# Splitting all expert weights into fp16 halves in the first six steps of a graph-attention and mixture-of-experts kernel

**Profiler page.** One profiled execution on the slowest core, in us unless ns is written; L12 is line 12 of the kernel. 1 busy time (PEld: TensorE's weight loads), 2 busy tenths in 40 slices (PEclk: granted clock), 3 DMA queues, 4 the chain that ended last, 5 costly groups with the idle time before them and its releaser, 6 DMA issues. The chain is left out here.

```text
span 996.6 us, 28509 instructions
## 1 busy us (share of the span) xinstructions
PE 876.3 (88%) x6798; PEld 770.2 (77%) x6799; DVE 701.1 (70%) x2326; ACT 553.4 (56%) x1179; POOL 522.6 (52%) x437
## 2 busy tenths in 40 slices
PE   3777888788888885299999999999999999999994
PEld 3666776677777764188888888888888888888884
DVE  4677899999999986356666666666666666666663
ACT  3566776666777763045555555555555555555552
POOL 5455887888788867514443334443334433334433
PEclk9898898888988986599999999999999999999998
DMA  5512455444433333534455544545544555544553
GB/s 202 170 53 102 167 158 177 165 150 143 137 137 138 118 116 123 182 50 66 65 68 69 74 64 64 66 67 69 74 64 64 66 67 71 72 64 64 68 67 37
DMA packets 137968, 98.04 MB, mean 98 GB/s; under 512 B 101136, under 2 KB 123984, under 8 KB 137808
## 3 DMA queue, kind: packets, MB, share of 16 engines
q1 hardware_dynamic: 110928, 61.75, 23.9%
q0 software_dynamic: 26592, 35.67, 21.4%
q10 hardware_dynamic: 416, 0.26, 0.1%
HBM read 32.33 MB, written 46.70 MB: 79 GB/s over the span
## 5 line engine op out<-in xcount | busy, mean ns | idle before, releaser
L572 POOL DMA_INDIRECT out_dram<-ys,tok x142 | 221.2, 1558 | 354.7 <-DVE ys L1245 319.6
L745 PE MATMUL bank<-xsT,w1h 128*128 128x256 f16 x2272 | 342.6, 274 | 16.4 <-DMA xsT<-expert_rows 16.4
L745 PEld LDWEIGHTS bank<-xsT,w1h 128*128 x2272 | 223.0, 98 | 42.8 <-issue 16.4
L904 ACT ACTIVATE sil<-bank,b1T 128x256 f32<-128x256 f32 x284 | 134.7, 474 | 209.8 <-PE bank L745 180.9
L1213 DVE SCALAR_TENSOR_TENSOR act<-bank,b1S,sil 128x256 f32<-128x256 f32 x284 | 137.2, 484 | 145.6 <-ACT sil L904 140.3
L745 PE MATMUL bank<-xsT,w1l 128*128 128x256 f16 x1136 | 217.6, 273 | 0.0
L667 PE MATMUL bank<-hs,pT 128*128 128x257 f32 x512 | 150.0, 444 | 49.1 <-DVE zb L1079 47.8
L557 POOL DMA_INDIRECT expert_rows<-xn,slot x128 | 143.8, 1124 | 46.0 <-issue 38.3
L667 PEld LDWEIGHTS bank<-hs,pT 128*128 128x128 f32 x512 | 109.4, 223 | 69.0 <-issue 49.6
L758 PE MATMUL bank<-w2l,ah 128*128 x568 | 154.8, 273 | 0.0
L758 PE MATMUL bank<-w2h,ah 128*128 x568 | 154.8, 273 | 0.0
(11 more groups left out here) (129 smaller groups left out, 1183.2 us busy)
## 6 DMA issues: line engine op xcount, KB each, us to landing
xt<-in_x_dram SPq DMA_DIRECT2D x16, 512.0 KB, 5.5
wst<-in_L_ffn_W_dram SPq DMA_DIRECT2D x16, 512.0 KB, 5.7
xr<-in_x_dram SPq DMA_DIRECT2D x16, 512.0 KB, 3.3
out_dram<-xr SPq DMA_DIRECT2D x16, 512.0 KB, 3.9
wst<-in_L_ffn_W_dram SPq DMA_DIRECT2D x16, 256.0 KB, 6.9
expert_rows<-pad SPq DMA_DIRECT2D x9, 260.0 KB, 2.6
out_dram<-ys,tok POOLq DMA_INDIRECT x142, 3.9
expert_rows<-xn,slot POOLq DMA_INDIRECT x128, 3.3
```

The lines of the kernel that those rows point to most:

```text
L572: pool.indirect_dma_start(out=acc_d, out_offset=bass.IndirectOffsetOnAxis(ap=tok[s][:, j:j + 1], axis=0), in_=ys[s][:, j, :], in_offset=No ...
L745: i_ = pe.matmul(o, w[:, e * KC + k, f:f + P], xsT[s][:, h * KC + k, :], start=(n_ == 0), stop=(n_ == 3 * KC - 1))
L904: act_(sil[m % 2][:, :], bank[2 + m][:, 0:T], ACT.Silu, bias=b1T[:, bass.ds(e * MT + m, 1)], scale=1.0 / (SX * SW)).then_inc(sil_done, 1)
```

**Starting point.**

| what | value |
|---|---|
| time, median of 3 runs (range) | 998.64 us (998.51 to 998.83) |
| profiled execution: own time / span | 998.35 us / 996.6 us |
| busy over the span: PE, DVE, ACT, POOL | 876.3, 701.1, 553.4, 522.6 us |
| busy in 245 to 270 us: PE, DVE, ACT, POOL | 21.71, 22.93, 16.02, 19.92 us of 25 |
| busy in 30 to 60 us: PE, DVE, ACT, POOL | 20.84, 19.15, 19.13, 16.61 us of 30 |
| first expert matmul with w1l starts | 423.3 us |
| granted TensorE clock in 245 to 270 us | 0.84 |

**Task.**

```python
h = layernorm(x) @ W
e = leaky_relu(s1[:, :, None] + s2[:, None, :], 0.2) * adj      # s1 = h@a1, s2 = h@a2
x = x + elu(softmax(e, axis=2) @ h + beta * h)
y = layernorm(x)
top2 = top_k(y @ Wg + bg, 2); w = softmax(top2 values)
a, g = split(y @ W1[e] + b1[e])                                  # W1: (8, 256, 1024)
out = x + sum over the two experts of w * ((silu(a) * g) @ W2[e] + b2[e])   # W2: (8, 512, 256)
```

**Change tried.** All sixteen units are split in steps 0 to 5: four, three, three, three, two and one. A unit has one of five staging places: the old pair, or one of four places in the still unwritten ends of `w1h`, `w2h`, `w1l`, `w2l`, read as fp32. SyncE loads units ahead, as places come free. ScalarE writes the high halves as before, at up to four points of a step. VectorE takes the low halves over from GpSimd, with scale and subtraction in one operation. GpSimd keeps the other work in its order. The load of `b2b` moves to step 5 and gets its own semaphore. Most of the diff unrolls the loop over `t` in the steps of TensorE, ScalarE, VectorE and GpSimd into the same calls in the same order.

```diff
+        SPLIT = (0, 4, 7, 10, 13, 15, 16)
+        SLOT = (0, 1, 2, 3, 0, 1, 2, 3, 0, 1, 2, 3, 1, 3, 4, 4)
+        def staged(u):
+
+            if SLOT[u] == 4:
+                return wst1[:, :], wst2[:, :, :]
+            w1, w2 = ((w1h, w2h), (w1l, w2l))[SLOT[u] // 2]
+            c = NCH - 4 + 2 * (SLOT[u] % 2)
+            return (w1[:, c:c + 2, :].bitcast(F32).rearrange("p a f -> p (a f)"),
+                    w2[:, c * KC:(c + 2) * KC, :].bitcast(F32).rearrange("p (k a) f -> p k (a f)", k=KC))
...
             def more_constants():
 
+                load_weights(0)
                 for i in range(2):
                     sp.dma_start(adj_nat[i], adj_v[:, 2 * i:2 * i + 2, :]).then_inc(adj_in, 16)
+                for u in LOADS[0][1:]:
+                    load_weights(u)
...
+            def load_weights(u):
+
+                v = max([v for v in range(u) if SLOT[v] == SLOT[u]], default=-1)
+                wait(sp, wlo_done, 2 * (v + 1))
+                w1, w2 = staged(u)
+                sp.dma_start(w1, W1_v[u]).then_inc(w_in[SLOT[u]], 16)
+                sp.dma_start(w2, W2_v[u]).then_inc(w_in[SLOT[u]], 16)
+
+            LOADS = (0, 1, 2, 3, 14), (4, 5, 6), (7, 8, 9), (10, 11, 12), (13,), (15,)
...
+                    if isinstance(b, int) and 0 < b < len(LOADS):
+                        for u in LOADS[b]:
+                            load_weights(u)
...
-                    wait(sp, wlo_done, 2 * b)
-                    sp.dma_start(wst1[:, :], W1_v[b]).then_inc(w_in, 16)
-                    sp.dma_start(wst2[:, :, :], W2_v[b]).then_inc(w_in, 16)
...
-                    pool.wait_ge(whi_done, 2 * b + 2)
-                    pool.nop(nofuse=True)
-                    pool.tensor_scalar(wst1[:, :], wst1[:, :], SW, 1.0, ALU.mult, ALU.mult).then_inc(wsc_done, 1)
-                    pool.tensor_scalar(wst2[:, :, :], wst2[:, :, :], SW, 1.0, ALU.mult, ALU.mult).then_inc(wsc_done, 1)
...
-                    pool.tensor_tensor(w1l[:, b, :], wst1[:, :], w1h[:, b, :], ALU.subtract).then_inc(wlo_done, 1)
-                    pool.tensor_tensor(w2l[:, bass.ds(b * KC, KC), :], wst2[:, :, :], w2h[:, bass.ds(b * KC, KC), :], ALU.subtract).then_inc(wlo_done, 1)
...
+            def weights_high(u):
+
+                w1, w2 = staged(u)
+                sc.wait_ge(w_in[SLOT[u]], 32 * loads_until(u))
+                if u >= NCH - 4:
+
+                    sc.wait_ge(wlo_done, 2 * (u - 1 if u > NCH - 3 else u - 3))
                 sc.nop(nofuse=True)
-                act_(w1h[:, b, :], wst1[:, :], ACT.Copy, scale=SW).then_inc(whi_done, 1)
-                act_(w2h[:, bass.ds(b * KC, KC), :], wst2[:, :, :], ACT.Copy, scale=SW).then_inc(whi_done, 1)
+                act_(w1h[:, u, :], w1, ACT.Copy, scale=SW).then_inc(whi_done, 1)
+                act_(w2h[:, u * KC:(u + 1) * KC, :], w2, ACT.Copy, scale=SW).then_inc(whi_done, 1)
...
+            def weights_low(u):
+                w1, w2 = staged(u)
+                ve.wait_ge(whi_done, 2 * u + 2)
+                ve.nop(nofuse=True)
+                ve.scalar_tensor_tensor(w1l[:, u, :], w1, SW, w1h[:, u, :], ALU.mult, ALU.subtract).then_inc(wlo_done, 1)
+                ve.scalar_tensor_tensor(w2l[:, u * KC:(u + 1) * KC, :], w2, SW, w2h[:, u * KC:(u + 1) * KC, :], ALU.mult, ALU.subtract).then_inc(wlo_done, 1)
```

More of the change, by code:

```diff
@@ L220, in build_gat_moe @@
         xr_in = [sem(f"xr_in{i}") for i in range(2)]
-        w_in = sem("w_in")
+        w_in = [sem(f"w_in{i}") for i in range(5)]
+        b2_in = sem("b2_in")
         adj_in = sem("adj_in")
@@ L310, in build_gat_moe @@
         added = [sem(f"added{i}") for i in range(2)]
-        REST = 3 + NI
+        REST = 2 + NI
         adj_nat = [xr[i][:, :, :].rearrange("p n c -> p (n c)").rearrange("p (n j) -> p n j", j=N) for i in range(2)]
@@ L357, in added_before, with loads_until, weight_units @@
             return 16 * JT * ((t - s) // 2) if isinstance(t, int) else t * (8 * JT) - 8 * JT * s
+        SPLIT = (0, 4, 7, 10, 13, 15, 16)
+        SLOT = (0, 1, 2, 3, 0, 1, 2, 3, 0, 1, 2, 3, 1, 3, 4, 4)
+        assert SPLIT[-1] == len(SLOT) == NCH and MT == 2 * KC * KC
+        def staged(u):
[5 more added lines that the diff above has]
+                    w2[:, c * KC:(c + 2) * KC, :].bitcast(F32).rearrange("p (k a) f -> p k (a f)", k=KC))
+        def loads_until(u):
+            return SLOT[:u + 1].count(SLOT[u])
+        def weight_units(G):
+            if not G[0] or not isinstance(G[0][0], int):
+                return ()
+            b = 2 * G[0][0] + G[0][1]
+            return tuple(range(SPLIT[b], SPLIT[b + 1])) if b + 1 < len(SPLIT) else ()
         def late(G):
@@ L395, in step @@
                         sp.dma_start(xt[1 - s][:, :, :], x_v[b + 1]).then_inc(x_in[1 - s], 16)
-                    wait(sp, wlo_done, 2 * b)
-                    sp.dma_start(wst1[:, :], W1_v[b]).then_inc(w_in, 16)
-                    sp.dma_start(wst2[:, :, :], W2_v[b]).then_inc(w_in, 16)
                     if isinstance(b, int) and b == 0:
                         more_constants()
+                    if isinstance(b, int) and b == 5:
+                        sp.dma_start(b2b[:, :, :], b2.rearrange("e c -> (e c)").partition_broadcast(P)).then_inc(b2_in, 16)
                     if isinstance(b, int) and b == 1:
@@ L510, in step @@
                 if G[1]:
[L511 to L516, removed]
-                    pool.nop(nofuse=True)
-                    pool.tensor_scalar(zb[s][:, :, :], hs[s][:, :, 2:C + 2], betat[:, 0:1], -1.0, ALU.mult, ALU.add).then_inc(bh_done, 1)
-                if G[3]:
[L520 to L527, removed]
@@ L538, in step @@
[L538 to L542, removed]
-                    pool.tensor_tensor(w1l[:, b, :], wst1[:, :], w1h[:, b, :], ALU.subtract).then_inc(wlo_done, 1)
-                    pool.tensor_tensor(w2l[:, bass.ds(b * KC, KC), :], wst2[:, :, :], w2h[:, bass.ds(b * KC, KC), :], ALU.subtract).then_inc(wlo_done, 1)
-                if next_graph(G) and G[4]:
+                    scaled_h(*G[1])
@@ L546, in step @@
+                if G[3]:
+                    rstd2(*G[3])
+                if next_graph(G) and G[1]:
                     rstd1(*next_graph(G))
                 if G[4]:
[L548 to L559, removed]
+                    scatter(*G[4], 0)
@@ new lines, in step, with scaled_h, rstd2 @@
+                if G[4]:
+                    scatter(*G[4], 1)
+            def scaled_h(q, s):
+                b = 2 * q + s
+                pool.wait_ge(h_sb, NI * b + NI)
+                wait(pool, rl_done, b - 1)
+                wait(pool, ez_done, b - 1)
+                pool.nop(nofuse=True)
+                pool.tensor_scalar(zb[s][:, :, :], hs[s][:, :, 2:C + 2], betat[:, 0:1], -1.0, ALU.mult, ALU.add).then_inc(bh_done, 1)
+            def rstd2(q, s):
+                b = 2 * q + s
+                pool.wait_ge(ln2_mv, NI * b + NI)
+                pool.nop(nofuse=True)
+                pool.tensor_scalar(ve2[:, :], mv2[:, :, 1], EPS, 1.0 / (SX * SX), ALU.add, ALU.mult).then_inc(ve2_done, 1)
+                pool.wait_ge(ve2_done, b + 1)
+                wait(pool, xn2_done, NI * b)
+                pool.tensor_tensor(rs2[:, :], ve2[:, :], halfs[:, :], ALU.pow).then_inc(rs2_done, 1)
@@ new lines, in scatter @@
+            def scatter(q, s, k):
+                b = 2 * q + s
+                pool.wait_ge(slot_done, b + 1)
+                pool.wait_ge(lo_done, b + 1)
+                pool.wait_ge(ed_done, b + 1)
+                pool.nop(nofuse=True)
+                for n in range(NI):
+                    pool.indirect_dma_start(
+                        out=rows_d, out_offset=bass.IndirectOffsetOnAxis(ap=slot[s][:, k * NI + n:k * NI + n + 1], axis=0),
+                        in_=xn2[s][:, n, :], in_offset=None).then_inc(scattered[s], 16)
@@ L588, in step @@
             def step(G):
[L589 to L609, removed]
+                if m := tile_at(G, 0, 3):
+                    attend(*m)
+                if m := tile_at(G, 0, 2):
+                    transpose_p(*m)
+                if G[4]:
+                    gate(G[4])
+                if m := tile_at(G, 1, 3):
+                    attend(*m)
+                if m := tile_at(G, 1, 2):
+                    transpose_p(*m)
+                if G[4] and late(G):
+                    ranks(G[4], rank_ps[1])
+                if G[0]:
+                    transpose_x(G[0])
+                if G[4] and not late(G):
+                    ranks(G[4], rank_ps[0])
+                if m := tile_at(G, 2, 3):
+                    attend(*m)
+                if m := tile_at(G, 2, 2):
+                    transpose_p(*m)
+                if G[0]:
+                    project(G[0], 0)
+                if G[0]:
+                    project(G[0], 1)
+                if m := tile_at(G, 3, 3):
+                    attend(*m)
+                if m := tile_at(G, 3, 2):
+                    transpose_p(*m)
+                if G[0]:
```

(251 more changed lines are left out.)

10 lines of the change are left out of this document (removed).

**Outcome.** Change in run time: +2.8%.

The changed kernel takes 1027.14 us (median of 4 runs, 1023.3 to 1028.72), the kernel before 998.58 us beside it: 2.8% slower, ratio 1.0284 with a 95% interval of 1.0254 to 1.0314. The profiled execution took 1028.72 us itself, the longest of the four, with a span of 1027.0 us; so differences read from the two traces come to 30.4 us, where the medians differ by 28.6 us.

The account below looks back on a forecast made before the run. The prediction took VectorE to set the pace in the first 400 us, where the change acts. From 998.6 us it subtracted 21 us for later steps and added 5 us for the early part: near 983 us, range 974 to 993.

Parts of the forecast that it names:

- The early steps come out about even, the first one costs 3 us, 5 us in all: Early steps: steps 1 to 4 about even, the first step 3 us longer, 5 us lost for the early part.
- The forecast's 21 us for steps 1 to 4: Steps 1 to 4: VectorE's added work for the weight units, 21 us, against some 19 us given back.
- VectorE sets the pace: First 400 us: VectorE, busy 22.9 of 25 us in 245 to 270 us, bounds the steps; TensorE is busy 21.7.
- The stretches by GpSimd would go: Later steps: without GpSimd's weight subtractions, VectorE's leaky step saves 1.7 us, its count update up to 0.8 us more.
- 1.9 us less in each of 11 later steps, 21 us: Later steps: each of about 11 takes 1.9 us less, 21 us gained; TensorE's idle time allows no more.
- ScalarE's two copies: Later steps: ScalarE loses its two weight copies, 1.05 and about 0.6 us, ahead of the evictions.
- The first step: First step: four units, 7.6 us of VectorE, and loads crowding the start; cost put at 3 us.
- The early wait of 6.30 us for the staged weights would go: Early steps: VectorE's 6.30 us wait for ScalarE before one leaky step, behind the single staged weight unit, disappears.
- 19 us given back in steps 1 to 4: Steps 1 to 4: vanished waits and GpSimd stretches return some 19 us against 21 us of added VectorE work.
- The expert stage keeps its time: Expert stage, after the early and later steps: bound by TensorE, its time stays unchanged.
- The strongest way to the other side: Start loses 10 us behind four loads, early steps 8 more, later steps gain 11: about 1005 us; slower: 0.09.

**Why the prediction was wrong.**

It said 983 us, range 974 to 993, and gave slower a chance of 0.09; the kernel took 1027.14 us, 28.6 us more than the kernel before. Step by step the two traces are compared at one place, the start of VectorE's pass that makes the low halves of a graph's rows. By it the early steps lost 30.0 us by step 6, where the forecast had 5 us, and the ten steps from 6 to 16 gained 1.8 us, where it had 21 us.

- **The early steps come out about even, the first one costs 3 us, 5 us in all: wrong, and the larger miss.** Step 6 was reached 30.0 us later. I had priced the new work by its length, 1.9 us a unit, and not by where it stands. This is the main cause of the slower time: in steps 2 to 5 VectorE's first low half stands at the head of the step, ahead of the attended tile that TensorE waits for, and waits there 4.3, 4.9, 6.3 and 7.9 us for ScalarE's high half. With only the first unit of each step moved some 5 us later in VectorE's order the kernel took 1010.32 us: 17.2 of the 28.6 us were gone. (The forecast's 21 us for steps 1 to 4 also left out the one unit of step 5, 1.9 us.)
- **What bounds the late steps: wrong.** The step that failed was "VectorE sets the pace", read from its 22.9 busy of 25 us. The late steps are a loop: VectorE's work from the low halves of the rows to the second attended tile, then TensorE's attends, transposes and projections without a gap, then ScalarE's evictions. VectorE's other work has slack. With an unused VectorE operation of 1.22 us added to the changed kernel in each of ten steps, just ahead of VectorE's wait for ScalarE before the low halves, a step took 22.48 us, as without it, and the kernel 1025.71 us; with the same operation right behind the low halves a step took 1.21 us more and the kernel 1041.50 us.
- **The stretches by GpSimd would go: right.** The leaky step fell from 2.38 to 0.66 us and the count update from 0.99 to 0.16 us.
- **1.9 us less in each of 11 later steps, 21 us: wrong by a factor of ten.** From step 6 to 16 the gain was 1.8 us in all, 22.65 to 22.48 us a step (the 23.1 us of the forecast is one step and not their mean). The stretched operations lay beside TensorE's gapless piece; VectorE's wait for ScalarE grew from 1.25 to 3.56 us instead. ScalarE's two copies ran beside that piece too. With the low halves moved to VectorE alone, one unit a step, the late steps took 22.75 us, no less than before.
- **The first step.** The forecast had 7.6 us of VectorE work there, partly in idle time. The first leaky step came 11.8 us late (32.09 instead of 20.32 us). With the first unit of each step moved later, and only one unit in the first step beside the same early loads, it came at 20.14 us. So the further units in ScalarE's and VectorE's order held it: their work, and ScalarE's waits for their loads, of which the longest was 3.0 us. How much each of the two cost was not tried. Giving those units to later steps bought only 3.2 us more in the total, 1007.16 us, since steps 4 and 5 then held more.
- **The early wait of 6.30 us for the staged weights would go: right in kind.** With the low halves on VectorE and one unit a step, VectorE's waits for ScalarE ahead of leaky steps between 20 and 80 us fell from 14.5 to 6.2 us, step 4 was reached 8.2 us earlier, and the kernel took 993.62 us. The forecast's 19 us given back in steps 1 to 4 did not show: in the change the gain is covered by the new waits.
- **The expert stage keeps its time: right**, 573.9 us in both traces.
- **The strongest way to the other side** had the engines standing in order behind large loads, 10 us in the first step, and gave 1005 us. For the first step it was near: 11.8 us were lost there, in part by ScalarE's wait of 3.0 us for the second unit's load, ahead of the copy that TensorE's projections need. For the early steps behind it, it had 8 us and no cause; there VectorE waited for ScalarE's work, and even the wait of 7.9 us in step 5 had only 0.98 us of a late load in it. For the later steps it had 11 us of gain, and there were 1.8 us.

What stays open: of the last 11.4 us, with the first unit of each step moved later, 8.1 us are there at step 4 and 7.4 us at step 16. The other 4 us arise in the last steps, where two groups of eight matmuls ran at half clock (3.80 and 3.79 us, against 2.00 us in the kernel before). With one unit in the first step 6.3 us of the early part go, but 3.1 us come back in two steps; how the rest divides between the high halves on ScalarE, some 26 us of its work in six steps, and the low halves on VectorE, some 30 us, was not tried.

**What to carry to other kernels.**

The busy share names the fullest engine, which need not be the one that holds the loop: follow one step from wait to wait, and count a saving only where the engine has no wait behind it before the loop closes. Where engines run in order, work put into idle time costs its wait as well as its length: put it behind the operation that others wait for, and never ahead of it when its own input comes late. When work is concentrated in few steps, compare it with the slack of those steps at the place where it will stand.

**What the runs showed of the hardware.**

- A TensorE group that follows a wait can run at half clock. In the kernel before TensorE stands 2.7 us for the attended tile; in the next 3 us the granted clock is 0.50, the lower level, 1.2 GHz, and the group of eight takes 3.56 us. The same group at full clock takes 1.90 us. After the change the wait is 2.91 us and the group takes 3.44 us. So behind such a wait the group took 1.5 to 1.7 us longer than at full clock, which comes on top of the wait. In 120 to 145 us, the stretch with the wait of 7.02 us, the granted clock is 0.66 on average, and was 0.93 there before; how much of the 30 us lost early is clock was not measured apart. The Trainium skill, page "TensorE: Matmul & The Clock Gate", section "What's actually happening", says that the gate sets the clock by how busy TensorE has lately been, 1.2 GHz when idle; the trace agrees.
- VectorE was stretched beside GpSimd's other passes too, and the stretch moves when the order shifts: the one-hot operation over 64 columns took 1.80 us before and 0.23 us after, and the leaky step behind the second attended tile 2.08 us after, where it took 0.68 us before. Beside each of the two long ones ran GpSimd's pass over 1024 columns for `zb` (1.13 and 1.12 us), and beside the two short ones it did not.
- The drain after step 16 has the same program in all kernels but not the same time, by the clock. From step 17 to 18 it is 14.7 us in the kernel before and in the one with the extra VectorE operation ahead of the low halves of the rows, and 17.0 to 17.1 us in the kernel after and the others: a group of eight matmuls took 3.79 us in the kernel after, its counterpart 2.00 us before. From step 16 to 17 it is 19.4 to 20.1 us in some and 22.0 to 22.1 us in others; with the first unit of each step moved later, a group of eight there took 3.80 us and its counterpart in the kernel after 2.00 us. So two draining steps can cost 4.4 us more or less between kernels that differ elsewhere.
